# One comparison of 500 columns in place of four of 125 for the one-hots of an edge group

## The edit

The four `tensor_scalar` comparisons, each of 125 lane numbers with one value per edge, become one `tensor_tensor` comparison over 4 x 125 elements. Its first operand is the row of lane numbers, repeated for the four tiles, its second the destination lanes of the four tiles, each repeated 125 times. Both lie in SBUF, as the result does. The values written, their buffer and the place in the order of the instructions are the same.

```diff
             def _(dve):
-                TT, TS = nc.vector.tensor_tensor, nc.vector.tensor_scalar
+                TT = nc.vector.tensor_tensor
                 dve.sem_inc(sum_free, 2)
...
                         bucket = tile_buckets(nc, S, b)
                         add_sum(nc, S.agg, pss, b, 0, bucket[0]).then_inc(s_acc, 1)
-                    for j in range(GT):
-                        TS(same[e.two][:, j, :], S.lanes[:, :], ww[:, j, D + 4:D + 5], None, ALU.is_equal)
+                    TT(same[e.two][:, :, :], bc(S.lanes[:, :], GT, 1), bc(ww[:, :, D + 4], P, 2), ALU.is_equal)
                     nc.vector.tensor_copy(S.take[:, bass.ds(e.g * GT, GT)].unsqueeze(2), ww[:, :, :].bitcast(I32)[:, :, D:D + 1])
```

## The program it belongs to

```python
x0 = up0[snd]
x1 = up1[snd]
sh0 = edge_sh[:, 0]
sh1 = edge_sh[:, 1:]
inv3 = 1.0 / jnp.sqrt(jnp.float32(3.0))
m0e = tpw[:, 0] * x0 * sh0[:, None] + tpw[:, 3] * jnp.einsum('ecx,ex->ec', x1, sh1) * inv3
m1e = tpw[:, 1][:, :, None] * x0[:, :, None] * sh1[:, None, :] + tpw[:, 2][:, :, None] * x1 * sh0[:, None, None]
msg0 = jax.ops.segment_sum(m0e, rcv, num_segments=n)
msg1 = jax.ops.segment_sum(m1e, rcv, num_segments=n)
```

## Where the time went without the edit

| what | value |
|---|---|
| time, median of 3 runs | 3522.13 us (3521.07 to 3523.5) |
| the profiled execution: own time | 3525.92 us |
| the profiled execution: span | 3524.2 us |
| VectorE busy over the span | 1915.6 us (54%) |
| GpSimd busy over the span | 1524.7 us (43%) |
| TensorE matmuls busy over the span | 2543.7 us (72%) |
| stretch 780 to 1300 us (520 us, 88 groups): VectorE busy | 491.87 us |
| same stretch: GpSimd busy | 413.24 us |
| same stretch: TensorE matmuls busy | 359.94 us |
| same stretch: ScalarE busy | 269.60 us |

### One profiled run, no edit

The page is one execution under the profiler, slowest core; times in us unless marked ns, Lnnn a source line. Parts: engine busy times, 40 slices in busy tenths (PEclk is TensorE's granted clock), DMA queues, the critical chain, the costliest instruction groups (busy, mean ns, idle before and its releaser), DMA issues. The chain is left out here.

```text
span 3524.2 us, 48414 instructions
## 1 busy us (share of the span) xinstructions
PE 2543.7 (72%) x10991; PEld 1906.0 (54%) x10992; DVE 1915.6 (54%) x5268; ACT 1400.5 (40%) x4244; POOL 1524.7 (43%) x1367
## 2 busy tenths in 40 slices
PE   0587777357666773479999983899999997377773
PEld 0443333145555553367777763777777776344442
DVE  9333323179999994422222122899999998311113
ACT  0221111045555551123333321788878775022221
POOL 4057777777777770000000001666666662410122
PEclk9888888679999997679999995999999999599997
DMA  4123333256666663040000003644444442221122
GB/s 136 38 86 116 114 115 116 104 172 182 178 179 182 182 179 91 0 97 1 0 0 0 0 0 125 202 125 125 125 125 125 125 125 55 58 61 43 54 74 84
DMA packets 183455, 343.58 MB, mean 97 GB/s; under 512 B 38028, under 2 KB 128640, under 8 KB 182135
## 3 DMA queue, kind: packets, MB, share of 16 engines
q0 software_dynamic: 79408, 220.16, 21.7%
q1 hardware_dynamic: 103989, 122.75, 10.9%
HBM read 247.00 MB, written 95.69 MB: 97 GB/s over the span
## 5 line engine op out<-in xcount | busy, mean ns | idle before, releaser
L1628 POOL DMA_INDIRECT e_got<-table,e_take x416 | 491.0, 1180 | 904.3 <-DVE e_take L1757 647.8
L784 POOL DMA_INDIRECT e_x<-table,e_rec x416 | 488.8, 1175 | 142.4 <-issue 113.3
L611 POOL DMA_INDIRECT edge_records<-pm_rec,pm_put x392 | 376.2, 960 | 234.6 <-POOLq L609 118.8
L802 PE MATMUL e_pss<-e_msg_a,e_same 128*125 128x256 f32 x832 | 283.8, 426 | 258.1 <-PEq L799 258.1
L802 PEld LDWEIGHTS e_pss<-e_msg_a,e_same 128*125 128x125 f32 x832 | 165.4, 209 | 321.9 <-issue 296.8
L821 ACT ACTIVATE e_prod<-e_x,e_rec 128x64 f32<-128x64 f32 x1248 | 308.9, 334 | 0.0
L1261 ACT ACTIVATE m_hid<-m_psh,m_bn 128x375 f32<-128x375 f32 x320 | 178.6, 608 | 321.7 <-ACTq L1256 321.7
L649 PE MATMUL pm_psw<-pm_M,pm_r 128*128 128x512 f32 x392 | 230.3, 718 | 94.7 <-PEq L646 93.7
L1195 DVE SCALAR_TENSOR_TENSOR x_nodes<-m_pso,m_weights,x_nodes 125x256 f32 (+1 forms) x200 | 82.0, 477 | 374.8 <-DVEq L1191 374.8
L803 PE MATMUL e_pss<-e_msg_b,e_same 128*125 128x256 f32 x832 | 274.0, 414 | 0.0
L1675 PE MATMUL e_pss<-sums,e_same 128*125 128x256 f32 x832 | 253.9, 387 | 2.7 <-PEq L1672 2.7
(11 more groups left out here) (353 smaller groups left out, 5373.1 us busy)
## 6 DMA issues: line engine op xcount, KB each, us to landing
e_rec<-edge_records SPq DMA_DIRECT2D x104, 536.0 KB, 4.3
mw<-in_fW SPq DMA_DIRECT2D x16, 512.0 KB
ro_rows<-rows_by_expert SPq DMA_DIRECT2D x64, 128.0 KB, 2.1
out_by_expert<-ro_y SPq DMA_DIRECT2D x64, 128.0 KB, 1.7
e_x<-table,e_rec POOLq DMA_INDIRECT x416, 3.5
e_got<-table,e_take POOLq DMA_INDIRECT x416, 3.4
rows_by_expert<-sums SPq DMA_DIRECT2D x4, 1600.0 KB, 21.9
edge_records<-pm_rec,pm_put POOLq DMA_INDIRECT x392, 2.4
```

What stands on the lines that cost most here:

```text
L611: pool.indirect_dma_start(S.rec, bass.IndirectOffsetOnAxis(put[e.slot][:, j:j + 1], 0), rec[e.slot][:, j, :], None).then_inc(out[e.slot], 16)
L784: pool.indirect_dma_start(x[e.slot][:, j, :], None, S.table1, bass.IndirectOffsetOnAxis(idx[:, j, D:D + 1], 0)).then_inc(x_in[e.slot], 16)
L802: nc.tensor.matmul(to, same[s][:, j, :], ma[s][:, j, C:C + D], start=True, stop=False)
L1628: pool.indirect_dma_start(got[s][:, j, C:C + T2], None, S.table2, bass.IndirectOffsetOnAxis(take[s][:, j:j + 1], 0)).then_inc(got_in[s], 16)
```

## Measured

About level: a run takes 0.42% less time than it did.

| | before | after |
|---|---|---|
| time, median of 6 runs on one chip | 3522.82 us | 3509.2 us |
| range of the runs | 3521.07 to 3532.47 us | 3507.24 to 3511.91 us |
| span of the profiled execution | 3524.2 us | 3505.5 us |
| first to last start of VectorE's first product (103 steps) | 721.35 to 1336.47 us | 722.03 to 1321.85 us |
| the same for one group | 5.97 us | 5.82 us |

The ratio of the times is 0.9958 with a 95% interval from 0.9945 to 0.9971: faster, by 3522.82 x 0.0042 = 14.8 us (the two medians alone differ by 13.6 us). From the first row of starts, the stage itself became 615.1 - 599.8 = 15.3 us shorter, so all of the gain lies in the first edge stage. The spans of the two profiled executions differ by 18.7 us; what goes beyond the stage is within the scatter of the runs.

The account below looks back on a forecast made before the run. The prediction took VectorE and GpSimd to share the first edge stage's pace. 104 groups x 0.2 us = 21 us, less a little for low-clock groups, gave about 18 us saved: 3504 us, range 3478 to 3525.

Parts of the forecast that it names:

- VectorE's chain sets the pace and shrinks: First edge stage: VectorE's own work of about 5.6 us a group shrinks by 0.2 to 0.25 us, to about 5.4.
- 104 x 0.2 = 21 us, less about 3 for groups at the low clock, 18 us: First edge stage: 0.2 us saved a group gives 21 us; low-clock groups take a little back, leaving about 18 us.
- The bottom of that range: First edge stage: VectorE alone sets the pace at 5.4 us a group, -50 us; the range was given from 3478 us.
- Two engines share the pace; GpSimd holds 0.9 us a group of waiting that moves with the change: First edge stage: GpSimd, never idle beyond 0.30 us between gathers, holds some 0.9 of waiting in its 5.91 us a group.
- The new comparison blocks gathers for 0.6 us, costing one about 0.45: GpSimd's gathers: the new comparison blocks for 0.6 us what the old ones let through, costing one gather about 0.45 us.
- The pair of groups that the prediction followed: Starts in two groups: one gather loses about 0.45 us, the next avoids most of 2.03 us; pair some 0.4 us shorter.
- The way to the other side: GpSimd keeps the pace; one gather every fourth group meets a 0.45 us block: 12 us more, 3534 us; slower has chance 0.14.

## Review

### Why the prediction was right, and which of its steps were not

The main cause is VectorE's chain in the first edge stage. The engine works through each of 104 edge groups without a gap except for short waits, and the four old comparisons held it for 0.786 us a group, counted from the first's start to the start of the next operation (their slot); the slot of the one new comparison is 0.642 us. That is 104 x 0.144 = 15.0 us, and 14.8 were measured. Cutting the new comparison into four of 125 columns, kind and operands kept, made the slot 0.846 us and brought the time back to 3524.84 us, ratio 1.0006 (0.9996 to 1.0015). With only three gathers of source rows a group in both kernels, so that GpSimd had about 2 us a group to spare, the change was worth 17.2 us (3516.53 us with the old comparisons, 3499.29 with the new one). So the gain neither needs GpSimd at its limit nor comes through it.

**"VectorE's chain sets the pace and shrinks": right in kind, mis-sized.** The prediction took 0.2 to 0.25 us a group, from recorded busy times (0.92 us for the four, 0.69 us for a product over 512 elements). It measured 0.144. Busy time counts the tail in which the next instruction has already begun. By start-to-start distances the old four are 0.786 us. The new one has 0.589 us where its lane numbers come from PSUM and 0.642 where both operands are in SBUF, because a gather begins beside it in nearly every group (0.643 us in the 96 groups with one, 0.589 in the 8 without).

**"104 x 0.2 = 21 us, less about 3 for groups at the low clock, 18 us": the term 0.2 was too large, the give-back too.** The difference of the slots alone is 104 x 0.144 = 15.0 us. Waits for TensorE grew from 9.1 to 12.5 us over 88 groups, but the waits at every fourth group fell from 12.4 to 9.6, so all of these waits rose by only 0.9 us. The measured 3509.2 us lies 5 us above the forecast of 3504 and inside the range. The bottom of that range does not follow from its own term: 50 us below 3522 is 3472 us, not 3478.

**"Two engines share the pace; GpSimd holds 0.9 us a group of waiting that moves with the change": wrong.** GpSimd was read as a second limit because its gathers and the gaps between them filled the stage. They fill it at different paces: in the middle of the stage the mean gather was 1181 ns before, 1141 after, and 1190 with the comparison cut in four. A gather that begins well inside one of VectorE's products of two SBUF operands stretches until that product is through: in the kernel after, all 98 that began 0.2 us or more into the later of the two 768-column products of a group (the one that makes `e_msg_b`) ended 0.82 us after its end. That gathers fall into step with VectorE by this is a reading of these rows, not a test of its own. With the fourth gather of each group left out, VectorE still waited 21.0 us over 88 groups against 22.3, and the kernel before came down by 7 us only, mostly at the two ends of the stage, where some of VectorE's waits did end with a gather. In the middle, nearly all of the waits that the prediction laid to gathers stand at every fourth group (0.56 us, the place where VectorE's loop over four groups turns) or end with TensorE's groups that ran partly at the lower clock (VectorE starts 0.27 us after their end).

**"The new comparison blocks gathers for 0.6 us, costing one about 0.45": wrong, the cost is on the other side.** In 82 of 84 groups a gather begins 0.01 us after the new comparison and takes 0.948 us, undelayed. It is the comparison that grows, from 668 ns with one operand in PSUM to 719 (the shortest of the 104 in the kernel after has 669 ns). The price is 104 x 0.053 = 5.5 us of a possible 20.5 us, and with the lane numbers in PSUM the kernel took 3502.22 us. In no run did a gather begin more than 0.02 us after the start of the new comparison, so whether it would hold a later one back, as the products of messages do, is not shown. The pair of groups that the prediction followed, to arrive at 0.2 us a group, used this block; that it came near the 0.15 us by which a group became shorter was luck.

**The way to the other side** (GpSimd keeps the pace and meets a new block, 3534 us) needed GpSimd as the limit, which the kernels with three gathers a group exclude for the middle of the stage, and a block of the gather beside the new comparison, which none of the 96 such gathers shows.

### What to carry to other kernels

Price short instructions on an in-order engine by the distance between starts, not by recorded duration: joining four small ones into one saved 0.144 us here, where durations promised 0.2 or more. An engine whose time is full is not yet a limit when its instructions stretch with another's; look for the wait on the other side, or give that engine less to do and see whether anything moves. For a pair that contends for SBUF, check which of the two pays before fearing the contention.

### What the runs showed of the hardware that was not expected

- The slot of VectorE's comparisons of 500 columns depends on how many instructions they are cut into: 0.786 us for 4 x 125 and 0.589 for 1 x 500 (lane numbers in PSUM). If both kinds cost the same per column, as an estimate, an instruction has a fixed part of (0.786 - 0.589) / 3 = 0.066 us and 1.05 ns a column. With two SBUF operands four of 125 columns took 0.846 us with a gather beside the first of them (100 groups) and 0.795 without (4 groups).
- A gather that begins 0.08 us after the start of a product of two SBUF operands took 2.03 us, but one that begins 0.01 us after the start of a comparison of two SBUF operands took 0.95 us and cost the comparison 0.05 us. In the kernel after, gathers that begin 0.2 us after the start of the 768-column product that makes `e_msg_b` took 1.55 us and ended 0.82 us after its end. The one of 2.03 us in the kernel before ended 0.82 us after the end of the next product of two SBUF operands (1118.31 + 2.03 = 1120.34 against 1119.10 + 0.42 = 1119.52). The moment of the start does not decide alone: gathers begun up to 0.03 us after the start of the 768-column product of `e_msg_a` were let through (30, over all six kernels) and those begun 0.04 us after it or later were held (224), but in the kernel with the comparison cut in four, 100 begun within 0.03 us of the start of that of `e_msg_b` were held as well. What within a gather needs SBUF at which moment was not measured.
- Of 88 TensorE groups in the middle of the stage, 65 before and 61 after took 3.69 us; the others ran partly at the lower clock and took 5.2 to 5.4 us. At 5.6 us of VectorE a group, with TensorE's next loads beginning about 0.57 us after VectorE's last operation, only the latter are late. What makes the clock fall was not tested.
